# First guess of the query/key inverse norms on ScalarE, and one Newton step in place of three

## The chip, the core and the metric

The kernel runs on one core of one Trainium2 chip. A core has a matrix engine (TensorE, PE here), a vector engine (VectorE, DVE), an engine for activation functions (ScalarE, ACT), GpSimd (POOL) and a sync engine (SP) that here only issues DMAs. Each runs its own instruction stream in order; streams wait for one another by semaphores. The metric is the time of one execution on the device in microseconds (us), as the median of several runs.

## The reference

An input of 4 batches x 1024 tokens x 128 features is normalised; a grouped-query attention branch ("a") and a two-layer local-attention branch are computed from it, and both are added to the input. The part that the change touches is the normalisation of queries and keys in the local attention, which happens in each of the two layers, with 8 heads of 64:

```python
def l2norm(t):
    return t / jnp.clip(jnp.linalg.norm(t, axis=-1, keepdims=True), 1e-12)

def _layer(x, wqkv, qs, ksc, wo, lg, lb, w1, b1, w2, b2):
    h = shift_token(x)
    q, k, v = jnp.split(h @ wqkv, 3, axis=-1)
    q, k, v = (to_heads(q), to_heads(k), to_heads(v))
    q = l2norm(q) * qs
    k = l2norm(k) * ksc
    q, k = rotary_xpos(q, k)
    o = local_attention(q, k, v)
    ...

x = L0_attn_x
xn = _layernorm(x, axis=-1)
x = x + _L0_attn_ref(xn, ...) + _L0_ffn_ref(xn, ...)
```

## The kernel before

The program is written by hand for each engine: the order of the instructions on an engine is the order of the code, and every wait is a semaphore count. Nothing is scheduled by a tool. It loops over 4 batches; in a batch comes the group-attention branch, then layers l = 0 and 1 of the local-attention branch. Features lie on partitions, tokens on columns, in two chunks c of 512 tokens.

In a layer, 8 tiles of 128 query or key features are made for each chunk (`query_key`, L593). ACT copies each out of PSUM as `raw` and squares it into `sq` (`raw_tile`, L982). SP exchanges rows of `raw` into `rot` by DMA. DVE forms the rotary products and their sum (`rotate`, L1249, and `rotated`, L1236). PE sums the squares of a head over its features (`sum_squares`, L598), ACT copies the sums (`copy_sums`, L1174), and PE turns them (`turn_sums`, L876, the product at L880), so that the 16 norms of a token lie along its row: 64 numbers a partition for a chunk.

DVE then takes the inverse roots (`norms`, L1424, by `inv_root`, L322): a floor of 1e-24 read from PSUM, a guess made on the bits of the number, three Newton steps of three instructions, and a split of the result for the keys into three bf16 parts. Each instruction waits for the one before through the semaphore `vector_step` (`link`). PE turns the parts (`turn_norms`, L884, product at L888), ACT copies them (`copy_norms`, L1047, at L1050), and PE spreads them (`spread_norms`, L892, product at L898) for `scale` (L1438), by which DVE multiplies the keys. Query norms are applied later, as a scale inside ACT's exponentials.

What is queued where: in layer l, while chunk 1 is made, DVE comes to `norms(0)` after the second tile of chunk 1; ACT comes to `copy_norms(l, 0)` after the fifth raw tile; PE comes to `turn_norms(0)` after the fifth product of chunk 1, so the products behind it wait there. `norms(1)` follows on DVE the last key scaling of chunk 0, in layer 0 also the two products of the branch's layer norm (L1372). On PE the scores of the first two windows (L750 and L758) stand ahead of `turn_norms(1)`. Then `window_attention` begins: DVE takes maxima (L1324) and multiplies them by query norms (L1326), ACT takes exponentials (L1058, L1064), PE turns and weighs, and after window 7's scores a product of the first heads follows (L805).

ACT can run a function only with the table set loaded that holds it. Loads stand as instructions of their own in its stream; here one is asked for at the start of a batch (L1147, a set with both logarithm and exponential), and the others are put in by the compiler where a function is not in the loaded set. In layer 1 the set for Gelu is loaded until the first exponential of `window_probs` (L1058).

Of the kernel before, what the change touches and what calls it, by code (L numbers as in the profile page):

```python
# [16 lines left out]

# [1 line left out]

# [7 lines left out]
ALU = mybir.AluOpType  # L29
ACT = mybir.ActivationFunctionType  # L30
AX_X = mybir.AxisListType.X

P = 128
# [3 lines left out]
CHUNKS = T // CH  # L37
# [5 lines left out]
HID = 341  # L43
HID_T = [(0, 128), (128, 128), (256, HID - 256)]
EPS = 1e-5

A_QUARTERS = 4
A_W = T // A_WIN // A_QUARTERS
# [63 lines left out]
def program(nc, x, wa, wo, wf1, wf2, wvr, vec, wb, wob, w1, w2, tabs, ident, center, ones, sum_heads, cbf, out):  # L112
    ctx = ExitStack()
    with ctx:
        def sb(name, shape, dt=F32):
            return ctx.enter_context(nc.sbuf_tensor(name, shape, dt))
# [3 lines left out]
        def sem(name, each=0):  # L120

            s = ctx.enter_context(nc.semaphore(name))
            each_batch[s.num] = each
            return s

        def at(b, s, n):

            return b * each_batch[s.num] + n
# [7 lines left out]
        bias = sb("bias", [P, V_N])  # L136
# [7 lines left out]
        ones_s = sb("ones_s", [P, P])  # L144
        sum_s = sb("sum_s", [P, 2, 32])
        eps_s = sb("eps_s", [P, 1])
        inv_norm = sb("inv_norm", [P, CHUNKS, TPC, 4, 4])
        CB = cbf.shape[1]
        cbf_s = sb("cbf_s", [P, CB], BF16)
# [52 lines left out]
        nw = sb("nw", [P, 4, 64])  # L202
# [6 lines left out]
        bank = ctx.enter_context(nc.psum_tensor("bank", [P, 8, 512], F32))  # L209
# [12 lines left out]
        setup_p = sem("setup_pool")  # L222
# [23 lines left out]
        side_free = sem("keys_scaled_aside", 16)  # L246
        sums_turned = sem("sums_of_squares_turned", 4)
        rot_rdy = [sem(f"rows_exchanged{s}", 256) for s in range(4)]
        rsp_rdy = sem("norms_split", 4)
        rt_full = sem("norms_turned", 4)  # L250
        rt_rdy = sem("norms_copied", 4)
# [107 lines left out]
        with nc.Block() as block:  # L359
# [18 lines left out]
            @block.gpsimd  # L378
            def _(pool):

                pool.memset(vS[0:64, 0, :], 0.0).then_inc(setup_p, 1)
                pool.memset(xT[:, 0:1], 0.0).then_inc(setup_p, 1)
                pool.memset(eps_s[:, :], EPS).then_inc(setup_p, 1)
                pool.memset(hTz[:, 0:A_WIN], 0.0).then_inc(setup_p, 1)

            @block.tensor
# [85 lines left out]
        with nc.Block() as block:  # L472
# [507 lines left out]
            def _(act):  # L980
                for b in range(BATCH):
# [65 lines left out]
                    def copy_norms(l, c):  # L1047

                        act.wait_ge(rt_full, at(b, rt_full, l * CHUNKS + c + 1))
                        act.activation(rT[:, c, :], bank[0:24, 6 + c, 0:256].bitcast(BF16), ACT.Copy).then_inc(rt_rdy, 1)  # L1050

                    def window_probs(l, t):

                        act.wait_ge(win_max, at(b, win_max, on(l, t) + 1))
                        if b or on(l, t) >= 2:
                            act.wait_ge(win_turned, at(b, win_turned, 2 * (on(l, t) - 1)))
                        for h in range(4):
                            ins = act.activation(prob[:, t % 2, 0, h, :], s_bank[t % 2][:, 0, h * P:(h + 1) * P],  # L1058
                                                 ACT.Exp, bias=negb[:, t % 2, 0, h:h + 1],
                                                 scale=query_norm(t)[:, h, 0:1],  # L1060
                                                 accum_out=sumb[:, t % 2, 0, h:h + 1])
                        ins.then_inc(win_exp, 1)
                        for h in range(4):
                            ins = act.activation(prob[:, t % 2, 1, h, :], s_bank[t % 2][:, 1, h * P:(h + 1) * P],  # L1064
                                                 ACT.Exp, bias=negb[:, t % 2, 1, h:h + 1],
                                                 scale=query_norm(t)[:, h, 1:2])
                        ins.then_inc(win_exp, 1)
# [105 lines left out]
                    for l in range(LAYERS):  # L1173
                        def copy_sums(c):  # L1174

                            act.wait_ge(ss_done, at(b, ss_done, (l * CHUNKS + c + 1) * 2))
                            act.activation(ss[:, c, :], bank[:, 4 + c, :], ACT.Copy).then_inc(sums_copied, 1)

                        if l:
                            for k in range(B_QK):  # L1180
                                raw_tile(l, 0, k)
                        for k in range(B_QK):
                            raw_tile(l, 1, k)
                            if k == 0:
                                copy_sums(0)
                            if k == 4:
                                copy_norms(l, 0)
                            i = values_use(l, k)
                            act.wait_ge(mm_full, at(b, mm_full, i + 1))
                            if l:  # L1190
                                act.wait_ge(win_heads, at(b, win_heads, on(l, 0)))
                            act.activation(vB[:, k, :], bank[:, i % RING, :], ACT.Copy)\
                               .then_inc(drained[i % RING], 1)
                            if l == 0 and k == 5:
                                layernorm("a_ln")
                        if l == 0:
                            ln_root("a_ln")
                        copy_sums(1)
                        window_attention(l)
                        a_hidden(l, 0)  # L1200
                        i = USE0[f"ln{l}"]
# [14 lines left out]
                        for c in range(CHUNKS):  # L1216
                            for f, (s, w) in enumerate(HID_T):
                                i = ffn_use(l, c, 2 * f + 1)
                                n = (l * CHUNKS + c) * 3 + f
# [12 lines left out]
            def _(dve):  # L1232
                link = linker(dve, v_link)
                for b in range(BATCH):
# [186 lines left out]
                           .then_inc(drained[i % RING], 1)  # L1421
                    for l in range(LAYERS):
                        vl = V_L + l * VL_N
                        def norms(c):  # L1424

                            dve.wait_ge(sums_turned, at(b, sums_turned, l * CHUNKS + c + 1))
                            y = inv_norm[:, c, :, :, :].rearrange("p t k e -> p (t k) e")
                            inv_root(dve, link, bank[:, 4 + c, :].rearrange("p (t e) -> p t e", e=32)[:, :, 0:4], 1e-24,
                                     ALU.max, 64, y)
                            y = inv_norm[:, c, :, :, 0:2]  # L1430
                            r_ = nw[:, 2, 0:32].rearrange("p (t k e) -> p t k e", t=TPC, k=4)
                            part = [rsp[:, c, :, 8 * m:8 * (m + 1)].rearrange("p t (k e) -> p t k e", k=4) for m in range(3)]
                            link(dve.tensor_copy(part[0], y))
                            link(dve.tensor_tensor(r_, y, part[0], ALU.subtract))
                            link(dve.tensor_copy(part[1], r_))
                            dve.tensor_tensor(part[2], r_, part[1], ALU.subtract).then_inc(rsp_rdy, 1)
# [8 lines left out]
                        if l:  # L1445
                            for k in range(B_QK):
                                turn_tile(l, 0, k)
                        for k in range(B_QK):
                            if k == 2:
                                norms(0)  # L1450
                            if k >= 6:
                                scale(0, k - 6)
                            turn_tile(l, 1, k)
                        scale(0, 2)
                        rotated(l, 1, B_QK - 1)
                        scale(0, 3)
                        if l == 0:
                            layernorm("a_ln")
                        norms(1)
# [204 lines left out]
```

## Time and profile before

| | us |
|---|---|
| three runs | 1174.39, 1174.98, 1177.10 |
| median | 1174.98 |
| the profiled execution | 1177.56 |
| its span, first to last instruction | 1175.8 |
| PE busy, weight loads apart | 1007.5 (86%) |
| DVE busy | 854.0 (73%) |
| ACT busy | 741.3 (63%) |
| POOL busy | 114.5 (10%) |

The profile is of one execution. "Busy" says how long an engine had an instruction in work, not that it set the pace; matmuls are pipelined, so a busy PE is not a PE at its peak. Idle time stands in the timelines in square brackets, with the instruction that ended it. A chain view follows the execution back from its last instruction, at each step to whatever released it.

### The profile page before, as it was taken

To read this page: it belongs to the slowest core of one execution; us is meant where nothing else is said; L and a number is where in the kernel's file an instruction comes from. 1 tells how busy PE (TensorE), PEld (TensorE's weight loads), DVE (VectorE), ACT (ScalarE), POOL (GpSimd) and SP (SyncE) were. 2 spreads that over 40 slices of the span, in tenths; PEclk is the share of its full clock that TensorE was granted. 3 is DMA by queue.
4 is the path that set the end of the run, shared out by engine and by line. 5 is a ranking of instruction groups with operands and counts; after the bars stand their busy time and mean duration, and the time that the engine had idled before them with its cause. 6 is when DMAs were issued, how large, how long until landed. Compare 5 with 4: busy or idle time off the path is not lost.

```text
span 1175.8 us, 24493 instructions
## 1 busy us (share of the span) xinstructions
PE 1007.5 (86%) x9350; PEld 545.9 (46%) x9422; DVE 854.0 (73%) x1842; ACT 741.3 (63%) x1672; POOL 114.5 (10%) x116
## 2 busy tenths in 40 slices
PE   3999799779999798968899878987898997997797
PEld 3653553255464264326457346333635534532552
DVE  5779965985677885788566897588857789549853
ACT  0477775587357695649635668565854767756673
POOL 1200110011210020002040002000204001100110
PEclk9999899989989999988998989997999998999899
DMA  7013201320002400240010330033000123012300
GB/s 300 20 52 112 51 1 54 108 52 19 19 20 91 121 2 1 99 112 2 19 37 2 117 95 2 0 117 95 2 18 20 47 91 77 1 36 103 73 19 19
DMA packets 38148, 65.44 MB, mean 56 GB/s; under 512 B 5392, under 2 KB 18320, under 8 KB 36112
## 3 DMA queue, kind: packets, MB, share of 16 engines
q1 hardware_dynamic: 36880, 61.77, 17.0%
q10 hardware_dynamic: 1152, 2.10, 0.5%
q8 instruction: 76, 1.25, 0.4%
q14 instruction: 40, 0.33, 0.1%
HBM read 12.47 MB, written 2.10 MB: 12 GB/s over the span
## 4 chain that ended last, share of the span: by engine, by line
PE 55%; DVE 17%; ACT 15%; issue 7%; DMA 2%; POOL 1%; SPq 0%; POOLq 0%; DVEq 0%; ACTq 0%
PE bank L557 28%; ACT prob L1058 6%; ACT prob L1064 4%; PE bank L644 3%; DVE qk L1246 3%; DVE ps_ L1271 3%; PE bank L772 3%; PE bank L758 3%; PE bank L843 3%; PE bank L631 2%; PE bank L788 2%; PE bank L805 2%; DMA rot<-raw 2%; PE bank L660 2%; PE bank L869 1%
## 5 line engine op out<-in xcount | busy, mean ns | idle before, releaser
L546 POOL TENSOR_TENSOR prob<-prob,recb 128x512 f32<-128x512 f32 x64 | 66.5, 1039 | 867.8 <-DVE recb L1347 867.8
L557 PE MATMUL bank<-hTz,wb_s 128*128 128x512 f32 x256 | 130.4, 612 | 0.0
L1058 ACT ACTIVATE prob<-bank,negb,inv_norm 128x128 f32<-128x128 f32 x256 | 121.4, 583 | 1.3 <-DVE negb L1326 1.2
L989 ACT ACTIVATE raw<-bank,vec_s 128x512 f32<-128x512 f32 x128 | 88.2, 689 | 37.5 <-PE bank L557 21.7
L1064 ACT ACTIVATE prob<-bank,negb,inv_norm 128x128 f32<-128x128 f32 x256 | 105.1, 606 | 0.0
L1271 DVE TENSOR_TENSOR ps_<-rot,tab_s 128x512 f32<-128x512 f32 x128 | 87.5, 684 | 22.2 <-DMA rot<-raw 22.1
L557 PE MATMUL bank<-hTz,w_s 128*128 128x512 f32 (+1 forms) x192 | 87.8, 602 | 12.1 <-DVE hTz L1372 12.1
L1267 DVE TENSOR_TENSOR pc<-raw,tab_s 128x512 f32<-128x512 f32 x128 | 87.3, 682 | 10.9 <-ACT raw L989 10.8
L1324 DVE TENSOR_REDUCE negb<-bank 128x8 f32<-128x1024 f32 x64 | 78.0, 1219 | 17.3 <-PE bank L758 17.0
L1246 DVE TENSOR_TENSOR qk<-pc,ps_ 128x512 f32<-128x512 f32 x128 | 87.3, 682 | 0.0
L772 PE MATMUL bank<-ident_s,prob 128*128 128x128 f32 x512 | 78.7, 297 | 6.4 <-POOL prob L546 6.2
L1058 ACT ACTIVATION_READ_ACCUMULATOR prob<-bank,negb,inv_norm 128x1 f32 x256 | 81.9, 332 | 0.0
L993 ACT ACTIVATE sq<-bank 128x512 f32<-128x512 f32 x128 | 76.3, 596 | 7.6 <-PE bank L605 7.5
L758 PE MATMUL bank<-qk 64*64 64x128 f32 (+1 forms) x2048 | 81.0, 299 | 0.0
L1226 ACT ACTIVATE vS<-bank,bias 128x512 f32<-128x512 f32 (+1 forms) x48 | 32.9, 686 | 74.1 <-PE bank L557 74.1
L758 PEld LDWEIGHTS bank<-qk 64*64 64x64 f32 x2048 | 63.8, 149 | 32.5 <-issue 32.5
L1492 DVE SCALAR_TENSOR_TENSOR oT<-bank,bias,vS 128x512 f32<-128x512 f32 (+1 forms) x48 | 36.0, 749 | 54.0 <-ACT vS L1226 54.0
L557 PE MATMUL bank<-wb_s,hTz 128*128 128x512 f32 x128 | 73.6, 658 | 0.0
L557 PEld LDWEIGHTS bank<-hTz,wb_s 128*128 128x128 f32 x256 | 47.0, 195 | 53.6 <-issue 51.3
L788 PE MATMUL bank<-probT,vS 128*64 128x64 f32 x1024 | 66.3, 228 | 5.9 <-issue 5.9
L772 PEld LDWEIGHTS bank<-ident_s,prob 128*128 128x128 f32 x512 | 59.7, 150 | 16.1 <-POOL prob L546 9.5
L788 PEld LDWEIGHTS bank<-probT,vS 128*64 128x64 f32 x1024 | 52.6, 137 | 26.5 <-issue 20.5
(165 smaller groups left out, 1969.3 us busy)
## 6 DMA issues: line engine op xcount, KB each, us to landing
rot<-raw SPq DMA_DIRECT2D x256, 128.0 KB, 2.0
vS<-vB SPq DMA_DIRECT2D x24, 512.0 KB, 5.6
vS<-vB SPq DMA_DIRECT2D x8, 384.0 KB, 7.3
xn_tok<-x SPq DMA_DIRECT2D x4, 512.0 KB, 4.2
tab_s<-tabs SPq DMA_DIRECT2D x1, 2048.0 KB, 20.3
qk<-x SPq DMA_DIRECT2D x4, 512.0 KB, 3.9
out<-qk SPq DMA_DIRECT2D x8, 256.0 KB, 2.3
wb_s<-wb SPq DMA_DIRECT2D x1, 1536.0 KB, 15.9
```

The costliest lines, as they stand in the source:

```text
L557: mm = pe.matmul(bank[0:m, i % RING, 0:n], lhs, rhs, start=(q == 0), stop=(q == len(parts) - 1))
L758: mm = pe.matmul(dst[64 * half:64 * half + 64, g, (h + 1) * P - w:(h + 1) * P], qk[r, h, q0:q0 + 64], qk[r, 4 + h, q0 + 64 - w:q0 + 64], s ...
L772: mm = pe.transpose(turn_bank[g][:, h * P:(h + 1) * P], prob[:, t % 2, g, h, :], ident_s[:, :])
L788: mm = pe.matmul(head_bank[1][64 * g:64 * g + 64, h * P + 64 * half:h * P + 64 * half + 64], v, probT[:, t % 2, g, h, 64 * half:64 * half ...
L989: act.activation(raw[:, jb % 4, :], bank[:, i % RING, :], ACT.Identity, scale=vec_s[:, g:g + 1]).then_inc(raw_rdy, 1)
L993: act.activation(sq[:, jb % 4, :], bank[:, i % RING, :], ACT.Square)\
L1058: ins = act.activation(prob[:, t % 2, 0, h, :], s_bank[t % 2][:, 0, h * P:(h + 1) * P], ACT.Exp, bias=negb[:, t % 2, 0, h:h + 1], scale=qu ...
L1064: ins = act.activation(prob[:, t % 2, 1, h, :], s_bank[t % 2][:, 1, h * P:(h + 1) * P], ACT.Exp, bias=negb[:, t % 2, 1, h:h + 1], scale=qu ...
L1246: dve.tensor_tensor(qk[:, qk_tile(k), cc(c)], pc[:, j % 2, :], ps_[:, j % 2, :], ALU.add).then_inc(sum_rdy, 1)
L1267: dve.tensor_tensor(pc[:, j % 2, :], raw[:, jb % 4, :], ct, ALU.mult)
L1271: dve.tensor_tensor(ps_[:, j % 2, :], rot[:, jb % 4, :], st, ALU.mult).then_inc(prod_rdy, 1)
L1324: link(dve.tensor_reduce(b_, s_bank[t % 2].rearrange("p g (h k) -> p g h k", h=4), AX_X, ALU.max, negate=True))
```

## The change

The floor becomes a step of its own on DVE (`floor_sums`), placed one tile earlier in the first chunk and ahead of the two layer-norm products in the second chunk of layer 0. ACT makes the first guess from the floored sums: the logarithm of 2^16 times the sum, then the exponential of minus half of it with a bias that takes the 2^16 back out (`guess_norms`). It does so after the fourth raw tile of chunk 1, and after `copy_sums(1)`. DVE waits for the guess, does one Newton step and the same split. In layer 1 the table set with logarithm and exponential is asked for ahead of the first raw tile. POOL sets one more constant at the start.

```diff
+                pool.memset(root_s[:, :], 0.5 * math.log(NORM_SCALE)).then_inc(setup_p, 1)
...
+                    def guess_norms(l, c):
+
+                        n = l * CHUNKS + c + 1
+                        act.wait_ge(sums_floored, at(b, sums_floored, n))
+                        act.activation(log_n[:, c, :], floor[:, c, :], ACT.Ln, scale=NORM_SCALE).then_inc(guess_log, 1)
+                        act.wait_ge(guess_log, at(b, guess_log, n))
+                        act.activation(inv_norm[:, c, :, :, :].rearrange("p t k e -> p (t k e)"), log_n[:, c, :], ACT.Exp,
+                                       bias=root_s[:, 0:1], scale=-0.5).then_inc(guessed, 1)
...
                         if l:
+                            act.preload_act_table_set("natural_log_exp_and_others")
                             for k in range(B_QK):
                                 raw_tile(l, 0, k)
                         for k in range(B_QK):
                             raw_tile(l, 1, k)
                             if k == 0:
                                 copy_sums(0)
+                            if k == 3:
+                                guess_norms(l, 0)
                             if k == 4:
                                 copy_norms(l, 0)
...
                         copy_sums(1)
+                        guess_norms(l, 1)
                         window_attention(l)
...
+                        def floor_sums(c):
+
+                            dve.wait_ge(sums_turned, at(b, sums_turned, l * CHUNKS + c + 1))
+                            v = floor[:, c, :].rearrange("p (a e) -> p a e", e=4)
+                            dve.tensor_scalar(v, bank[:, 4 + c, :].rearrange("p (t e) -> p t e", e=32)[:, :, 0:4], 1e-24,
+                                              None, ALU.max).then_inc(sums_floored, 1)
+
                         def norms(c):
 
-                            dve.wait_ge(sums_turned, at(b, sums_turned, l * CHUNKS + c + 1))
-                            y = inv_norm[:, c, :, :, :].rearrange("p t k e -> p (t k) e")
-                            inv_root(dve, link, bank[:, 4 + c, :].rearrange("p (t e) -> p t e", e=32)[:, :, 0:4], 1e-24,
-                                     ALU.max, 64, y)
+                            dve.wait_ge(guessed, at(b, guessed, l * CHUNKS + c + 1))
+                            y = inv_norm[:, c, :, :, :].rearrange("p t k e -> p (t k e)")
+                            step, slope = nw[:, 2, 0:64], nw[:, 3, 0:64]
+                            link(dve.tensor_tensor(step, y, y, ALU.mult))
+                            link(dve.scalar_tensor_tensor(slope, step, -0.5, floor[:, c, :], ALU.mult, ALU.mult))
+                            link(dve.scalar_tensor_tensor(y, slope, 1.5, y, ALU.add, ALU.mult))
...
                         for k in range(B_QK):
+                            if k == 1:
+                                floor_sums(0)
                             if k == 2:
                                 norms(0)
...
                         scale(0, 3)
+                        floor_sums(1)
                         if l == 0:
                             layernorm("a_ln")
                         norms(1)
```

How the instructions stand, by engine. First DVE in layer 0, around the inverse roots of the first chunk, before (`nw` is the scratch tile, `inv_norm` the result):

```order
L1271 TENSOR_TENSOR ps_<-rot,tab_s 128x512 [waits rows_exchanged0]
L1267 TENSOR_TENSOR pc<-raw,tab_s 128x512 [waits raw_copied,rotated]
L1246 TENSOR_TENSOR qk<-pc,ps_ 128x512 [waits rotary_products]
L1271 TENSOR_TENSOR ps_<-rot,tab_s 128x512 [waits rows_exchanged1]
L328 TENSOR_SCALAR nw<-bank 128x64 [waits sums_of_squares_turned]
L329 TENSOR_SCALAR inv_norm<-nw 128x64 [waits vector_step]
L331 TENSOR_TENSOR nw<-inv_norm 128x64 [waits vector_step]
L332 SCALAR_TENSOR_TENSOR nw<-nw 128x64 [waits vector_step]
L333 SCALAR_TENSOR_TENSOR inv_norm<-nw,inv_norm 128x64 [waits vector_step]
```

The last three rows come twice more, and the split follows. The same place now, with its own line numbers:

```order
L1293 TENSOR_TENSOR ps_<-rot,tab_s 128x512 [waits rows_exchanged0]
L1450 TENSOR_SCALAR floor<-bank 128x64 [waits sums_of_squares_turned]
L1289 TENSOR_TENSOR pc<-raw,tab_s 128x512 [waits raw_copied,rotated]
L1268 TENSOR_TENSOR qk<-pc,ps_ 128x512 [waits rotary_products]
L1293 TENSOR_TENSOR ps_<-rot,tab_s 128x512 [waits rows_exchanged1]
L1458 TENSOR_TENSOR nw<-inv_norm 128x64 [waits norms_first_guess]
L1459 SCALAR_TENSOR_TENSOR nw<-nw,floor 128x64 [waits vector_step]
L1460 SCALAR_TENSOR_TENSOR inv_norm<-nw,inv_norm 128x64 [waits vector_step]
L1464 CAST rsp<-inv_norm 128x4x8 [waits vector_step]
```

Between `floor` and the Newton step there are now the three rotary instructions of a tile, and the Newton step waits for ACT (`norms_first_guess`); the split begins with the CAST.

ACT in layer 1, from the last values tile of chunk 1 to the first exponentials, before (`vS<-bank` is `copy_sums(1)`, `rT<-bank` is `copy_norms`):

```order
L989 ACTIVATE raw<-bank,vec_s 128x512 [waits rotary_products,product_ready]
L993 ACTIVATE sq<-bank 128x512 [waits squares_summed]
L1192 ACTIVATE vB<-bank 128x512 [waits window_heads_ready,product_ready]
L1177 ACTIVATE vS<-bank 128x512 [waits squares_summed]
L1050 ACTIVATE rT<-bank 24x512 [waits norms_turned]
L1058 ACT_TABLE_LOAD [waits window_probs_turned]
L1058 ACTIVATE prob,sumb<-bank,negb,inv_norm 128x128 [waits window_maxima_ready]
L1058 ACTIVATE prob,sumb<-bank,negb,inv_norm 128x128 x3
```

The same place now:

```order
L998 ACTIVATE raw<-bank,vec_s 128x512 [waits rotary_products,product_ready]
L1002 ACTIVATE sq<-bank 128x512 [waits squares_summed]
L1213 ACTIVATE vB<-bank 128x512 [waits window_heads_ready,product_ready]
L1195 ACTIVATE vS<-bank 128x512 [waits squares_summed]
L1065 ACTIVATE log_n<-floor 128x64 [waits sums_of_squares_floored]
L1067 ACTIVATE inv_norm<-log_n,root_s 128x64 [waits norms_log]
L1059 ACTIVATE rT<-bank 24x512 [waits norms_turned]
L1076 ACTIVATE prob,sumb<-bank,negb,inv_norm 128x128 [waits window_probs_turned,window_maxima_ready]
```

The logarithm and the exponential stand ahead of the norms' copy, and the table load has left this place. It is found where ACT goes from layer 0's last Gelu tiles (`vS<-bank,bias`) to layer 1, before:

```order
L1226 ACTIVATE vS<-bank,bias 128x512 [waits bank1_drained,product_ready]
L1226 ACTIVATE vS<-bank,bias 85x512 [waits bank3_drained,product_ready]
L989 ACTIVATE raw<-bank,vec_s 128x512 [waits rotary_products,product_ready]
L993 ACTIVATE sq<-bank 128x512 [waits squares_summed]
L989 ACTIVATE raw<-bank,vec_s 128x512 [waits rotary_products,product_ready]
```

And now:

```order
L1248 ACTIVATE vS<-bank,bias 128x512 [waits bank1_drained,product_ready]
L1248 ACTIVATE vS<-bank,bias 85x512 [waits bank3_drained,product_ready]
L1198 ACT_TABLE_LOAD
L998 ACTIVATE raw<-bank,vec_s 128x512 [waits rotary_products,product_ready]
L1002 ACTIVATE sq<-bank 128x512 [waits squares_summed]
L998 ACTIVATE raw<-bank,vec_s 128x512 [waits rotary_products,product_ready]
```

The load stands between the last Gelu and the first raw tile. In all there are 40 loads in ACT's stream before, and 40 now.

## Rows read from the trace of the kernel before

**Rows 1.** The page, part 4: shares of the chain that ended last, by engine.

```profile
PE 55%; DVE 17%; ACT 15%; issue 7%; DMA 2%; POOL 1%; SPq 0%; POOLq 0%; DVEq 0%; ACTq 0%
```

**Rows 2.** Groups of instructions, DVE, by form: busy us, mean ns, idle before.

```profile
L331 DVE TENSOR_TENSOR nw<-inv_norm 128x64 f32<-128x64 f32 x48 | 10.8, 225 | 1.7
```

**Rows 3.** Timeline (start us, us, what, idle before), DVE, batch 1, layer 0.

```profile
382.62 0.22 DVE L328 TENSOR_SCALAR nw<-bank 128x64 f32<-128x64 f32 x1
...
403.23 0.21 DVE L328 TENSOR_SCALAR nw<-bank 128x64 f32<-128x64 f32 x1
...
406.81 1.22 DVE L1324 TENSOR_REDUCE negb<-bank 128x8 f32<-128x1024 f32 x1
```

**Rows 4.** Timeline, ACT, the same stretch.

```profile
383.65 0.60 ACT L1192 ACTIVATE vB<-bank 128x512 f32<-128x512 f32 x1
...
407.38 0.59 ACT L1050 ACTIVATE rT<-bank 24x512 bf16<-24x512 bf16 x1 [6.69 <-PE bank L888]
408.27 0.46 ACT L1058 ACTIVATE prob<-bank,negb,inv_norm 128x128 f32<-128x128 f32 x1 [0.30 <-DVE negb L1326]
```

**Rows 5.** Timeline, PE, the same stretch.

```profile
404.46 1.10 PE L758 MATMUL bank<-qk 64*64 64x128 f32 x32
406.95 0.40 PE L888 MATMUL bank<-cbf_s,rsp 128*24 128x128 bf16 x4 [1.38 <-DVE rsp L1436]
```

**Rows 6.** Timeline, ACT and PE, batch 3, layer 0, first chunk.

```profile
954.51 0.60 ACT L1192 ACTIVATE vB<-bank 128x512 f32<-128x512 f32 x1
...
957.94 0.39 PE L888 MATMUL bank<-cbf_s,rsp 128*24 128x128 bf16 x4 [1.82 <-DVE rsp L1436]
```

**Rows 7.** Timeline, DVE, batch 1, layer 1, first chunk.

```profile
500.80 0.21 DVE L328 TENSOR_SCALAR nw<-bank 128x64 f32<-128x64 f32 x1
```

**Rows 8.** Timeline, ACT, batch 1, layer 1.

```profile
499.30 0.60 ACT L1192 ACTIVATE vB<-bank 128x512 f32<-128x512 f32 x1
...
525.76 0.59 ACT L1050 ACTIVATE rT<-bank 24x512 bf16<-24x512 bf16 x1 [7.65 <-PE bank L888]
526.36 1.28 ACT L1058 ACT_TABLE_LOAD   x1
527.66 0.46 ACT L1058 ACTIVATE prob<-bank,negb,inv_norm 128x128 f32<-128x128 f32 x1
```

**Rows 9.** Timeline, PE, batch 1, layer 1: the stall, and scores later.

```profile
504.51 0.56 PE L888 MATMUL bank<-cbf_s,rsp 128*24 128x128 bf16 x4 [3.61 <-DVE rsp L1436]
...
520.73 1.98 PE L758 MATMUL bank<-qk 64*64 64x64 f32 x32
```

**Rows 10.** Timeline, PE and ACT, batch 3, layer 1, second chunk.

```profile
1094.90 0.39 PE L888 MATMUL bank<-cbf_s,rsp 128*24 128x128 bf16 x4 [0.18 <-DVE rsp L1436]
...
1097.23 0.46 ACT L1058 ACTIVATE prob<-bank,negb,inv_norm 128x128 f32<-128x128 f32 x1
```

**Rows 11.** Timeline, ACT, batch 1, where layer 0 ends and layer 1 begins.

```profile
476.26 0.68 ACT L1226 ACTIVATE vS<-bank,bias 85x512 f32<-85x512 f32 x1 [1.03 <-PE bank L557]
477.37 0.69 ACT L989 ACTIVATE raw<-bank,vec_s 128x512 f32<-128x512 f32 x1 [0.42 <-PE bank L557]
...
482.52 0.69 ACT L989 ACTIVATE raw<-bank,vec_s 128x512 f32<-128x512 f32 x1 [1.85 <-PE bank L557]
```

**Rows 12.** Groups of instructions, ACT, by form.

```profile
L1213 ACT ACT_TABLE_LOAD x8 | 10.3, 1283 | 0.1
...
L1019 ACT ACTIVATE oT<-bank 128x256 f32<-128x256 f32 x16 | 6.3, 397 | 9.4 <-PE bank L678 9.4
...
L1123 ACT ACTIVATE oT<-oT 128x512 f32<-128x512 f32 x8 | 4.5, 619 | 0.0
```

**Rows 13.** The chain in order of time: start us, us, what.

```profile
436.18 3.43 PE bank L805 x8
...
555.61 3.44 PE bank L805 x8
```

**Rows 14.** Windows, PE: us, busy us, TensorE clock, DMA share, GB/s.

```profile
505.00:506.00 1.00, 1.00 (x2) 0.50 0.00 0
```

More of the change, by code:

```diff
@@ L20 @@
+import math
 from contextlib import ExitStack
@@ L45 @@
 EPS = 1e-5
+NORM_SCALE = 2.0 ** 16
 A_QUARTERS = 4
@@ L146, in program @@
         eps_s = sb("eps_s", [P, 1])
+        root_s = sb("root_s", [P, 1])
+        floor = sb("floor", [P, 2, 64])
+        log_n = sb("log_n", [P, 2, 64])
         inv_norm = sb("inv_norm", [P, CHUNKS, TPC, 4, 4])
@@ L248, in program @@
         rot_rdy = [sem(f"rows_exchanged{s}", 256) for s in range(4)]
+        sums_floored = sem("sums_of_squares_floored", 4)
+        guess_log = sem("norms_log", 4)
+        guessed = sem("norms_first_guess", 4)
         rsp_rdy = sem("norms_split", 4)
```

## The prediction, made before the changed kernel had been run

> **What bounds the kernel now.** I read the chain that ended last first: no engine has it alone, PE holds 55% of it, DVE 17% and ACT 15% [rows 1]. So the question is where in the chain the changed instructions sit. The inverse roots are taken 16 times: 4 batches, 2 layers, 2 chunks of 512 tokens. I therefore read the timelines of DVE, ACT and PE around one of each kind (batch 1), and looked at the other batches for what differs.
>
> In each of the 16 places DVE runs 15 small steps (floor, integer guess, nine Newton steps, four for the split into bf16 parts), each waiting for the one before. A Newton step takes 225 ns and 35 ns pass before it, 0.26 us [rows 2]. The block of 15 lasts 3.58 us (403.23 to 406.81) [rows 3]. Who waits for it differs by place. First chunk: PE's turn of the norms (L888) stands ahead of all further products in PE's queue, and PE idles before it 1.82 us in batch 3's layer 0 and 3.61 us in batch 1's layer 1 [rows 6, 9]. Second chunk, layer 0: PE has finished the first scores and idles 1.38 us before L888 [rows 5], ACT copies the result and then waits for the maxima, which DVE makes behind the same block [rows 3, 4]. Second chunk, layer 1: there ACT copies the norms at 525.76, loads a table set for 1.28 us and starts the first exponential at 527.66 [rows 8]. All four are on the chain.
>
> What follows doesn't depend on how the place was reached: from the first exponential to the early output product (L805) it is 27.91 us in layer 0 (408.27 to 436.18) and 27.95 in layer 1 (527.66 to 555.61) [rows 4, 8, 13]; the other six lie between 27.7 and 28.2. So I take what is gained before the first exponential as gained at the end.
>
> **What is removed and added on DVE.** The guess and six of nine Newton steps go: 0.23 + 6 x 0.26 = 1.79 us. The floor moves forward and no longer makes the next step wait: I count 0.14 in place of 0.25 (between 0.07 and 0.25). What stands between the guess and the end of the split is 3.58 - 0.25 - 1.79 = 1.54 us.
>
> **What is added on ACT.** A Ln and an Exp on 64 columns. Neither is in the trace. A copy of 256 columns takes 0.40 us [rows 12], one of 512 takes 0.60 [rows 4], so 0.8 ns a column; an Exp of 512 takes 0.62 [rows 12], so 0.26 at 64; a bias from a tile makes the 0.60 of 512 columns 0.68 [rows 11], so 0.34 for the Exp. With three hand-overs of 0.03 a pair is 0.70 us. Bounds: 0.40, the time of the one copy of 256 columns [rows 12], and 1.1, two of the 0.46 us of 128 columns [rows 8] with the hand-overs doubled; I stay near the lower half because 64 columns are fewer than either. The bounds move only the first of the four places below, by 4 x 0.3 up or 4 x 0.4 down. ACT does the pair only when it comes to it, and that decides place by place.
>
> Layer 0, first chunk: ACT comes to the pair where the copy of the fourth values tile starts, 383.65 [rows 4]; the guess is there at 384.35, but DVE stands ready from 382.62 [rows 3]. DVE waits 1.7 us, then needs 1.54: 385.89, against 382.62 + 3.58 = 386.20. Gain **0.31**. Batches 0 and 2 read alike. In batch 3 ACT is less late (954.51): 954.51 + 0.70 + 1.54 + 0.08 for the last step's tail gives 956.83, against a PE that starts at 957.94 and is released 0.04 before [rows 6]. Gain **1.07**. Together 3 x 0.31 + 1.07 = 2.0.
>
> Layer 0, second chunk: the floor stands before two products of the layer norm, ACT is idle (6.69 us before 407.38) [rows 4], so the guess is made beside these products. DVE gains 3.58 - 1.54 - 0.14 = 1.90. ACT's copy can come forward by PE's idle time only, 1.38 [rows 5], to 406.00, the exponential behind it to 406.50; by the maxima it would be 406.37. Gain 408.27 - 406.50 = 1.77, I take **1.75**; four times, 7.0.
>
> Layer 1, first chunk: ACT reaches the pair at 499.30, so the guess is there at 500.00 [rows 8]; DVE comes at 500.80 + 0.14 [rows 7]. No wait: **1.90**, four times 7.6. PE's stall shrinks from 3.61 [rows 9] to 1.7.
>
> Layer 1, second chunk: with the table set in place the exponential can follow the copy directly, 0.50 after its start instead of 1.90: gain **1.40** in batches 1 and 2, where PE's scores end last and the shorter block itself gives nothing. In batches 0 and 3 PE waits 0.18 for the split [rows 10], so 1.58. Sum 2 x 1.40 + 2 x 1.58 = 6.0.
>
> **The table load that is moved.** It now stands where layer 1 begins, after the last Gelu (476.26 + 0.68 = 476.94). It takes 1.28, so the first raw tile comes at 478.24 instead of 477.37, 0.87 late, and so do the two behind it; then ACT has 1.85 us of idle time until 482.52 [rows 11]. Cost nothing; without that cover it would be 0.87 x 4 = 3.5. The next instruction starts 0.02 us behind a load in the row [rows 8]. The Trainium skill (ScalarE: Activation LUTs, What ACT_TABLE_LOAD costs) puts 1.38 us of draining beside the 1.28 of a load, 2.66 in all; by that the tile would be 2.25 late, 0.40 more than the idle time, and the sum smaller by 1.6; the trace decides for 1.28. Delays of ACT's copies by the pair in the first chunks (0.70) fall into the time in which ACT and PE wait for L888 anyway (PE's 3.61 us in layer 1 [rows 9], 1.82 in batch 3's layer 0 [rows 6], of which 1.7 and 0.75 are left); I count nothing, and if that cover is gone in layer 0, 0.7 x 4 = 2.8. The extra memset of POOL is in the setup: nothing.
>
> **Sum.** 2.0 + 7.0 + 7.6 + 6.0 = 22.6 us. The profiled execution took 1177.56 us (span 1175.8): 1155.0. The median of the three runs is 1174.98, 2.6 lower: **1152.4, I say 1152.5**.
>
> **The rivals.** (A) PE's clock comes back as well. Behind the stall of 3.61 the granted clock reads 0.50, the 1.2 GHz level [rows 14], and later in that layer 32 score matmuls take 1.98 us [rows 9] where layer 0's take 1.10 [rows 5]. If the shorter stalls spare these spells: two groups of scores in each of batches 1 and 2, 4 x 0.88 = 3.5, and up to 1.0 behind each of five stalls (layer 1 and batch 3's layer 0), 5.0: 1144. Against it: an idle time of only 1.82 us [rows 6] was also followed by 0.50, and 1.7 is left. The Trainium skill (TensorE: Matmul & The Clock Gate, Part 1) says that throttled is the default state and that activity releases it; a PE that idles less would by that rule keep 2.4 GHz more often. The batch 3 row doesn't bear that out for an idle time of this length.
>
> (B) Less arrives. Either the first chunks' gain (2.0 + 7.6) is taken back by waits for the rotation's transfers in the second half: 1162; or slow spells fall on scores that were fast, 2 x 0.88 in up to six layers, 10.6 at most: 1163. For it: the spells lie differently in each batch. Against the first: these transfers are issued from tiles that PE makes behind L888, so they move with it.
>
> (C) Slower than before: Ln and Exp are served from different table sets, as in this kernel's layer norm, where a load of 1.28 stands before each of the two (the second of them in [rows 12]). Then a pair costs 0.70 + 2.57, in ACT's queue, with DVE waiting in all 16 places: 41.1, less at most 12 x 0.9 (the lead of the guess in layer 1's first chunk) = 30.3 late, against 22.6: 1183 or more. It decides from a pair of (22.6 + 10.8) / 16 = 2.1 us over mine. Against it: the built program holds 40 loads before and after and none in a pair.
>
> (D) No change: DVE is not on the path in either chunk and the load is hidden; the idle times of PE and ACT exclude it.
>
> **How the numbers follow.** Forecast (gain 17 to 27) 0.60; A beyond that 0.15; B (gain 3 to 17) 0.19; C 0.02; D 0.03; another slowdown 0.01. The range leaves out the far ends of A and B: 1144 to 1162. The measurement can tell about 0.2%, 2.3 us: faster 0.94, within 0.2% 0.03, slower 0.03.
>
> **What would show it.** DVE's block from first Newton step to the next work near 1.54; in layer 0's first chunk DVE waiting some 1.5 us for ACT's Exp; PE's idle before L888 in the first chunk near 0.75 (batch 3, layer 0) and 1.7 (layer 1), none in the second chunks; no load before the first exponential of layer 1, one at its start with ACT idle still left before the fourth raw tile. Wrong if a pair exceeds 1.1 us, if ACT waits at its pair for the floor, or if 27.9 no longer holds from the first exponential on.

## The result and the profile after

The changed kernel takes **1139.87 us** in the median of four runs (1138.71 to 1141.94), the kernel before 1176.04 in the same comparison (four runs, 1174.39 to 1177.26): a ratio of **0.9695, 95% interval 0.9675 to 0.9716**. The forecast was 1152.5 with a range of 1144 to 1162: the direction held, the time lies below the range. The profiled execution took 1138.71 us (span 1136.9) against 1177.56 (span 1175.8), so the spans differ by 38.9 us, the medians by 36.2, where the sum said 22.6.

Timeline of DVE after the change, batch 1, layer 0, first chunk (columns as in [rows 3], of which this is the counterpart). L1458 to L1460 are the one Newton step, L1467 ends the split:

```profile
371.06 0.22 DVE L1450 TENSOR_SCALAR floor<-bank 128x64 f32<-128x64 f32 x1
...
374.61 0.23 DVE L1458 TENSOR_TENSOR nw<-inv_norm 128x64 f32<-128x64 f32 x1 [1.52 <-ACT inv_norm L1067]
...
376.04 0.19 DVE L1467 TENSOR_TENSOR rsp<-nw,rsp 128x32 bf16<-128x32 f32 x1
376.15 0.68 DVE L1289 TENSOR_TENSOR pc<-raw,tab_s 128x512 f32<-128x512 f32 x1
```

From the Newton step to the next work it is 1.54 us, as forecast, and DVE waits 1.52 for the guess, as forecast ("some 1.5"). Timeline of ACT at the same place, against [rows 4]:

```profile
373.94 0.26 ACT L1065 ACTIVATE log_n<-floor 128x64 f32<-128x64 f32 x1
374.23 0.35 ACT L1067 ACTIVATE inv_norm<-log_n,root_s 128x64 f32<-128x64 f32 x1
374.48 0.58 ACT L1213 ACTIVATE vB<-bank 128x512 f32<-128x512 f32 x1
```

The pair takes 0.64 us (373.94 to the end of the exponential at 374.58; 0.70 forecast). Timeline of PE in batch 1, layer 1, against the stall of 3.61 in [rows 9]:

```profile
486.59 1.06 PE L614 MATMUL bank<-sq,sum_s 128*32 128x512 f32 x8
489.36 0.39 PE L897 MATMUL bank<-cbf_s,rsp 128*24 128x128 bf16 x4 [1.70 <-DVE rsp L1467]
489.68 1.12 PE L566 MATMUL bank<-wb_s,hTz 128*128 128x512 f32 x2
```

1.70 us of stall are left, as forecast, in all four batches, and 0.74 in layer 0. But the product behind it takes 1.12 us for two matmuls, and the windows (PE: us, busy us and instructions, clock, DMA share, GB/s) say why that matters: where [rows 14] had 0.50 behind the stall, this has full clock.

```profile
490.00:491.00 1.00, 1.00 (x3) 1.00 0.00 0
491.00:492.00 1.00, 1.00 (x4) 1.00 0.00 0
```

ACT's timeline where layer 1 begins and at its second chunk's norms, against [rows 11] and [rows 8]: the load stands behind the last Gelu copy, the first raw tile 0.01 us behind it, 0.96 of the 1.85 us of cover is left before the fourth raw tile, and the first exponential follows the copy of the norms without a load.

```profile
463.01 0.68 ACT L1248 ACTIVATE vS<-bank,bias 85x512 f32<-85x512 f32 x1 [1.03 <-PE bank L566]
463.71 1.28 ACT L1198 ACT_TABLE_LOAD   x1
465.00 0.69 ACT L998 ACTIVATE raw<-bank,vec_s 128x512 f32<-128x512 f32 x1
...
469.27 0.69 ACT L998 ACTIVATE raw<-bank,vec_s 128x512 f32<-128x512 f32 x1 [0.96 <-PE bank L566]
...
503.30 0.26 ACT L1065 ACTIVATE log_n<-floor 128x64 f32<-128x64 f32 x1 [1.59 <-DVE floor L1450]
...
508.51 0.59 ACT L1059 ACTIVATE rT<-bank 24x512 bf16<-24x512 bf16 x1 [4.58 <-PE bank L897]
509.00 0.43 ACT L1076 ACTIVATE prob<-bank,negb,inv_norm 128x128 f32<-128x128 f32 x1
```

**Where the 38.9 us went.** I cut each batch and layer at the turn of the sums (L880 before, L889 after), the turn of the norms (L888, L897), the first exponential and the early product, on the timelines. The last column is from one more profile of each kernel (the repeats below).

| stretch, all batches together | forecast gain | first pair of profiles | second pair |
|---|---|---|---|
| layer 0, turn of sums to turn of norms, first chunk | 2.0 | 32.03 to 29.94: 2.1 | 2.05 |
| layer 1, the same | 7.6 | 41.13 to 33.80: 7.3 | 7.4 |
| layer 0, from there to the first exponential | 7.0 | 86.27 to 76.12: 10.2 | 10.0 |
| layer 1, the same | 6.0 | 86.97 to 75.61: 11.4 | 10.4 |
| first exponential to early product | 0 | 222.50 to 219.63: 2.9 | 0.85 |
| everything else (group attention, feed-forward) | 0 | 706.90 to 701.80: 5.1 | 1.4 |
| sum | 22.6 | 38.9 | 32.0 |

The two first-chunk terms are right to 0.3 us. Apart from 1.0 us in batch 1 (told below), the surplus is in stretches where PE's instructions are the same before and after, and where its clock is not. The windows of half a microsecond added up, PE stood at the granted clock 0.50 (the 1.2 GHz level) for some 108 us of the execution before and 56 after (98 and 66 in the second pair).

### The profile page after: what moved, and what is told of

It is laid out like the page before. It is cut to its first block, busy times and chain, and to the rows that moved or that the text cites. A ratio compares the mean times of both kernels' runs of the same rounds, so it can differ in the third digit from the quotient of the medians.

```text
span 1136.9 us, 24414 instructions
## 1 busy us (share of the span) xinstructions
PE 990.5 (87%) x9350; PEld 538.7 (47%) x9422; DVE 827.5 (73%) x1730; ACT 747.4 (66%) x1704; POOL 114.5 (10%) x117
## 4 chain that ended last, share of the span: by engine, by line
PE 56%; DVE 16%; ACT 16%; issue 8%; POOL 1%; DMA 1%; SPq 0%; POOLq 0%; DVEq 0%; ACTq 0%
PE bank L566 27%; ACT prob L1076 6%; DVE qk L1268 4%; ACT prob L1082 4%; PE bank L767 4%; DVE ps_ L1293 4%; PE bank L653 3%; PE bank L781 3%; PE bank L852 3%; PE bank L640 2%; PE bank L797 2%; PE bank L814 2%; PE bank L669 2%; PE bank L759 1%; PE bank L878 1%
## 5 line engine op out<-in xcount | busy, mean ns | idle before, releaser
L566 PE MATMUL bank<-hTz,wb_s 128*128 128x512 f32 x256 | 126.7, 597 | 0.0
L1076 ACT ACTIVATE prob<-bank,negb,inv_norm 128x128 f32<-128x128 f32 x256 | 120.0, 565 | 0.0
L1082 ACT ACTIVATE prob<-bank,negb,inv_norm 128x128 f32<-128x128 f32 x256 | 103.5, 584 | 0.0
L1289 DVE TENSOR_TENSOR pc<-raw,tab_s 128x512 f32<-128x512 f32 x128 | 87.3, 682 | 10.4 <-ACT raw L998 10.3
L1076 ACT ACTIVATION_READ_ACCUMULATOR prob<-bank,negb,inv_norm 128x1 f32 x256 | 77.9, 314 | 0.0
L566 PE MATMUL bank<-wb_s,hTz 128*128 128x512 f32 x128 | 69.5, 625 | 0.0
L797 PEld LDWEIGHTS bank<-probT,vS 128*64 128x64 f32 x1024 | 52.6, 137 | 26.5 <-issue 20.5
## 6 DMA issues: line engine op xcount, KB each, us to landing
tab_s<-tabs SPq DMA_DIRECT2D x1, 2048.0 KB, 20.7
```

The lines of the kernel that those rows point to most:

```text
L566: mm = pe.matmul(bank[0:m, i % RING, 0:n], lhs, rhs, start=(q == 0), stop=(q == len(parts) - 1))
L797: mm = pe.matmul(head_bank[1][64 * g:64 * g + 64, h * P + 64 * half:h * P + 64 * half + 64], v, probT[:, t % 2, g, h, 64 * half:64 * half ...
L1289: dve.tensor_tensor(pc[:, j % 2, :], raw[:, jb % 4, :], ct, ALU.mult)
```

## The experiments

Theory, formed from the two traces: the instructions gained what the sum said, and the shorter stalls let PE keep its clock, which is worth the rest. Rival: the rest comes from the moved work itself (a longer block removed, a load less in the way), and the clock only follows.

**The load alone.** Kernel before, with one line more at the start of layer 1:

```diff
                         if l:
+                            act.preload_act_table_set("natural_log_exp_and_others")
                             for k in range(B_QK):
                                 raw_tile(l, 0, k)
```

> The kernel before with one part of the change alone: the table set is asked for at the start of layer 1, nothing else. Theory (parts add up, each as its own rows say): the first exponential of layer 1 follows the copy of the norms by 0.50 us in place of 1.90, 4 x 1.40 = 5.6 us, 1170.4 against 1176. Rival (the clock's slow spells fall where the work's timing happens to put them, and the 13.6 us beyond the forecast are of that kind): the shift by 1.4 us a layer moves the spells as well, and the total moves by several us more or less than 5.6, with no stall made shorter.

Measured: 1171.87 us (10 runs) against 1176.38 (19 runs), ratio 0.9976 (0.9955 to 0.9997). The norms' turn to the first exponential shrank from 2.33 to 0.92 in batch 1 and to 1.32 in the other three, 4.4 us in all where 5.6 were expected. ACT in batch 0, layer 1, shows what is late next:

```profile
240.24 0.59 ACT L1050 ACTIVATE rT<-bank 24x512 bf16<-24x512 bf16 x1 [5.49 <-PE bank L888]
241.13 0.46 ACT L1058 ACTIVATE prob<-bank,negb,inv_norm 128x128 f32<-128x128 f32 x1 [0.30 <-DVE negb L1327]
```

DVE's maxima, behind the long block, end last there. So the load is worth 1.40 a place only together with the shorter block; in the changed kernel it is 0.93 everywhere.

**The Newton steps alone.** Kernel before, its integer guess kept, one Newton step in place of three:

```diff
-            for _ in range(3):
+            for _ in range(steps):
...
-                                     ALU.max, 64, y)
+                                     ALU.max, 64, y, 1)
```

> The kernel before with the integer guess and one Newton step instead of three for the query and key norms: ScalarE has no part in it. Two Newton steps are left out of the computation. The block on DVE is 6 x 0.26 = 1.56 us shorter. Theory: first chunk of layer 0 3 x 1.08 + 1.56 (PE idles no longer than that), second 4 x 1.5, first chunk of layer 1 4 x 1.56, second 2 x 0.18: 17.4 us without any change of the clock, 1158.6. If shorter stalls also keep the clock up (the granted clock's half-speed spells behind the stalls of 3.61 us vanish where 2.05 us are left), another 5 to 12: 1147 to 1154.

Measured: 1156.18 us, ratio 0.9835 (0.9805 to 0.9865), 2.4 below the sum by instructions. PE's stalls in layer 1 fall to 1.77 to 2.06 us. Behind two of the four the clock still goes, as in this timeline and these windows of PE in batch 1, where two matmuls take 1.54 in place of 1.12:

```profile
497.77 0.39 PE L888 MATMUL bank<-cbf_s,rsp 128*24 128x128 bf16 x4 [2.06 <-DVE rsp L1436]
498.10 1.54 PE L557 MATMUL bank<-wb_s,hTz 128*128 128x512 f32 x2
```
```profile
499.00:500.00 1.00, 1.00 (x2) 0.50 0.00 0
```

**The clock alone.** Kernel before, with products that nobody reads filling PE's waits ahead of the turn of the norms; no semaphore and no dependence changes:

```diff
                         def turn_norms(c):
+                            for _ in range(((5, 0) if c else (4, 14))[l]):
+                                pe.matmul(bank[:, 6 + c, :], identb, amask[0], start=True, stop=True)
                             pe.wait_ge(rsp_rdy, at(b, rsp_rdy, l * CHUNKS + c + 1))
```

> The kernel before with bf16 products that nothing reads put into PE's waits ahead of the turn of the norms: 4 in the first chunk of layer 0, 14 in that of layer 1, 5 in the second chunk of layer 0. They fit into the idle times of 1.08, 3.61 and 1.38 us, so no wait gets shorter; only PE is busy in it. Theory (idle time of PE is what lets its clock fall): the half-clock spells behind the five stalls are gone, the total of 108.7 us at half clock falls by 17 or more, and the time falls by 5 to 12 us with every engine's work unchanged: 1164 to 1171. Rival (the spells' places are chance): the time stays within 2 us of before.

Measured: 1170.98 us (10 runs), ratio 0.995 (0.993 to 0.9971), 5.4 us less. PE's timeline and windows in batch 1, layer 1:

```profile
498.46 2.97 PE L887 MATMUL bank<-cbf_s 128*128 128x512 bf16 x13 [0.16 <-issue]
501.91 0.39 PE L890 MATMUL bank<-cbf_s,rsp 128*24 128x128 bf16 x4 [0.48 <-DVE rsp L1438]
502.23 1.13 PE L557 MATMUL bank<-wb_s,hTz 128*128 128x512 f32 x2
```
```profile
502.00:503.00 1.00, 1.00 (x6) 1.00 0.00 0
503.00:504.00 1.00, 1.00 (x3) 1.00 0.00 0
```

The turn comes no earlier (layer 1's stretch from layer 0's early product up to it is 273.87 us against 273.92; in layer 0 it is 32.7 us from the turn of the sums to it, in place of 32.0), and still the time falls: from the turn of the first chunk's norms to that of the second it is 73.8 us in layer 1 in place of 77.65, and in batch 3's layer 0 19.55 in place of 21.20. That is the clock by itself, and it speaks against the rival. Not all of the clock comes back: between the two turns of layer 1 some 20 us still stand at half clock, of 27 before.

**Repeats.** The two kernels once more, one profiled execution each, to see what of the difference stays.

> The kernel before once more, unchanged, for a second trace of it. Theory: half-clock spells again behind each stall of 3.6 us in layer 1 and 95 to 120 us of them in all. Rival (chance): places and total differ widely, down to the 56.5 us that the changed kernel shows.

> The changed kernel once more, unchanged, for a second trace. Theory (short idle times keep the clock): again no half-clock spell behind any of the four 1.70 us stalls, 50 to 70 us at half clock in all, and no rotation wait in batch 1's layer 0. Rival (the low figure of 56.5 us was chance): some stall of 1.70 us is followed by a spell and the total is near the 95 to 105 us of the kernel before.

Measured: 1175.35 and 1143.43 us. Layer 1's stalls of 3.33 to 3.61 and batch 3's of 1.77 in layer 0 are again followed by half clock, the stalls of 1.70 again by none. The 5.1 us of "everything else" shrink to 1.4, the 2.9 behind the first exponential to 0.85: most of these two was the draw of one execution.

**Three Newton steps behind ScalarE's guess.** The changed kernel with its step done three times:

```diff
+                            for _ in range(3):
                                 link(dve.tensor_tensor(step, y, y, ALU.mult))
...
```

> The changed kernel with three Newton steps instead of one: DVE's part is undone, ScalarE's guess and the moved load stay. DVE's block is 1.56 us longer and begins no earlier. Theory: PE's idle time ahead of the first chunk's turn goes from 0.74 to 2.3 us (layer 0) and from 1.70 to 3.26 (layer 1), 8 x 1.56 = 12.5; in the second chunks 0.5 of it is covered by the scores, 8 x 1.05 = 8.4; together 21 us, and with half-clock spells back behind the long stalls of layer 1 another 3 to 6: 1161 to 1167 against 1140. Rival (ScalarE's guess as such carries the gain): under 10 us lost.

Measured: 1166.41 us, ratio 0.9926 (0.9911 to 0.994): the two steps are worth 26.5 us. PE's stalls grow from 0.74 to 2.30 and from 1.70 to 3.25, 1.56 us for six instructions, so 0.26 each as in [rows 2]. PE behind the stall of batch 1, layer 1, and of batch 3, layer 0:

```profile
504.11 0.39 PE L897 MATMUL bank<-cbf_s,rsp 128*24 128x128 bf16 x4 [3.25 <-DVE rsp L1468]
504.43 1.13 PE L566 MATMUL bank<-wb_s,hTz 128*128 128x512 f32 x2
...
949.22 0.39 PE L897 MATMUL bank<-cbf_s,rsp 128*24 128x128 bf16 x4 [2.29 <-DVE rsp L1468]
949.54 1.98 PE L566 MATMUL bank<-wb_s,hTz 128*128 128x512 f32 x2
```

The longer stall kept its clock here and the shorter lost it. The length of a stall alone doesn't decide.

**Without the preload.** The changed kernel without its line `act.preload_act_table_set(...)`; the built program then holds 52 loads instead of 40, in layer 1 one before each Ln and one before each Exp.

> The changed kernel without the request for the table set at the start of layer 1. The built program then has 52 loads in place of 40: in layer 1 one before each logarithm and one before each exponential of the guess. It is the forecast's slower rival, in layer 1 alone. Theory: a pair takes 0.64 + 2 x 1.30 = 3.2 us there; first chunk: the guess comes at 489.3 on the trace's scale instead of 486.7, DVE is ready at 487.7, so 1.6 us late; second chunk: the pair is on the path with 2.6 more, of which up to 1.5 are hidden behind slow scores, 1.1 to 2.6. Four batches: 11 to 17 us, 1151 to 1157, more if the longer stall (3.3 us) brings the slow clock back (up to 1162).

Measured: 1158.57 us, ratio 0.9867 (0.9849 to 0.9884), 18.7 more than the changed kernel. ACT and PE in batch 1, layer 1, and PE's windows:

```profile
491.28 1.28 ACT L1065 ACT_TABLE_LOAD   x1
492.57 0.26 ACT L1065 ACTIVATE log_n<-floor 128x64 f32<-128x64 f32 x1
492.84 1.28 ACT L1067 ACT_TABLE_LOAD   x1
```
```profile
496.20 0.60 PE L897 MATMUL bank<-cbf_s,rsp 128*24 128x128 bf16 x4 [3.44 <-DVE rsp L1466]
```
```profile
496.00:497.00 1.00, 0.80 (x5) 0.55 0.29 113
497.00:498.00 1.00, 1.00 (x2) 0.50 0.40 150
```

Two loads make the guess 2.57 us later. The stall grows by 1.74, 7.0 us in four batches, and the clock goes behind each of the four: from this turn to the next layer 1 takes 78.0 us instead of 71.9, though only 0.7 of these 6.1 us is longer waiting at the second turn. Here the stalls come back and the clock's share of layer 1 is lost with them. With three Newton steps stalls nearly as long (3.25) lost it in one batch of four, so these two runs do not give one rule.

**The guess one raw tile earlier in layer 0**, where DVE waits 1.52 us for it:

```diff
-                            if k == 3:
+                            if k == 2 + l:
                                 guess_norms(l, 0)
```

> The changed kernel with the guess of the first chunk in layer 0 one raw tile earlier in ScalarE's queue. DVE waited 1.5 us for the guess there; the floor is ready before ScalarE comes to it. Theory: the wait falls to 0.1 or less, and PE's idle time of 0.74 us ahead of the turn is gained, 4 x 0.74 = 3.0 us: 1137. Rival (the copies and raw tiles behind the pair now come later and PE waits for them instead): within 1 us of the changed kernel's 1140.

Measured: 1139.42 us (1136.3 to 1141.46), no difference from the changed kernel. Yet the step did what it was to do: the stall of 0.74 is gone, and from the turn of the sums to that of the norms it is 6.57 us in place of 7.48, 3.7 in four batches. In the profiled execution (1139.23 us) it went here: in batch 0 the stretch up to the group attention's output, which comes before any edited instruction, took 95.98 us against 91.35, with a long spell at half clock. The other three runs have no profile, so for the median this is not shown. Windows of PE in this kernel, then in the changed kernel:

```profile
52.00:64.00 12.00, 11.78 (x147) 0.50 0.01 3
```
```profile
52.00:64.00 12.00, 11.84 (x237) 0.94 0.01 3
```

PE is busy in both and does 147 matmuls in one, 237 in the other.

**Unread products where the attention begins.** In the changed kernel the clock is still lost in nearly every layer while PE waits there for DVE and ACT (398.0 us is one place). This fills those waits:

```diff
                             n = side_n(l, c, k)
+                            if c:
+                                for _ in range(((3, 0, 4, 1), (3, 0, 3, 1))[l][k]):
+                                    pe.matmul(bank[:, 5, :], identb, amask[0], start=True, stop=True)
...
+                        if t == 2:
+                            for _ in range((3, 4)[l]):
+                                pe.matmul(bank[:, 5, :], identb, amask[0], start=True, stop=True)
                         if t >= 2:
                             pe.wait_ge(win_exp, at(b, win_exp, 2 * on(l, t - 1)))
```

> The changed kernel, with bf16 products whose result nobody reads put on TensorE ahead of its waits at the start of the window attention (ahead of the spreading of the second chunk's norms and ahead of the third tile's scores: 11 in layer 0, 11 in layer 1, in each of the four batches). In the changed kernel a spell of 3.4 to 6.8 us at the granted clock 0.50 begins at these waits in nearly every layer (398.0 and 510.5 us, for example) and 32 score matmuls then take 1.99 us instead of 1.10. Theory (what the clock costs is paid through idle TensorE, and unread products give it back): the spell at this place goes in most layers, the time from the first exponential to the early output product falls from 27.2 to 27.9 us by about 0.7, eight times 0.7 = 5.5 us: about 1134 us; between 1131 and 1137. Rival (the spells only move to a later place, or the stretch behind the first exponential is set by the exponentials and maxima, whatever TensorE's clock): within 1.5 us of the changed kernel's 1139.9.

> The same unread products in the version whose guess stands one raw tile earlier in layer 0 (it measured 1139.4 us, and its spans from the early output product to the turn of the norms were 0.9 us shorter in batches 1 to 3 and 3.7 us longer in batch 0, where a spell of 13.7 us at half clock lay in the first 64 us). Theory A (the earlier guess is worth 0.9 us a batch, 3.6 in all, and batch 0's spell was chance): 3.6 us below the version with the products alone, about 1130.5. Theory B (the earlier guess gives its gain back through the clock): within 1 us of the version with the products alone.

Windows and timeline of PE where the attention of batch 1, layer 0, begins, in the changed kernel and then with the products (the same score products come at 399.55 in one and at 404.20 in the other):

```profile
398.00:400.00 2.00, 1.30 (x10) 0.58 0.00 0
```
```profile
399.55 1.99 PE L767 MATMUL bank<-qk 64*64 64x128 f32 x32
```
```profile
401.00:403.00 2.00, 1.76 (x7) 1.00 0.18 38
403.00:405.00 2.00, 2.00 (x34) 1.00 0.00 0
```
```profile
404.20 1.10 PE L770 MATMUL bank<-qk 64*64 64x128 f32 x32
```

The products alone: 1138.7 us (1136.49 to 1144.96), ratio 0.9661 (0.9635 to 0.9688) to a kernel before of 1179.11 in this comparison. At the place the theory held: the first exponential to the early product fell from 219.6 to 214.3 us, 5.3 where 5.5 were expected. Whether the total fell is unclear: the ratio is 0.34% under the changed kernel's 0.9695, and the two intervals overlap. The profile is of the slowest of the five runs (1144.96); two spells of 13.7 us in the group attention of batches 0 and 2 cost more there than was won. Part of the gain also came back just ahead of the place, much as the rival has it: the stretch itself holds no half clock any more (34 us of it in the changed kernel), but in layer 1, between the two turns of the norms, half clock grew from 6.8 to 20.5 us, and from the first turn to the first exponential it is 79.0 us in place of 75.6. With the earlier guess too: **1133.59 us (1132.62 to 1139.29), ratio 0.9634 (0.9606 to 0.9661)**, the fastest kernel of the study, 5.1 below the products alone where 3.6 were expected; in its profile the long spells are absent (some 32 us at half clock), and layer 1's stretch ahead of the first exponential is 77.0 us, where the earlier guess without products has 74.8. Five runs each overlap, so the difference between these two is read as likely, not as measured to a microsecond.

## Why the prediction was wrong, step by step

**The cost of the instructions: right.** 0.26 us for a linked Newton instruction (0.26 by the run with three steps), 0.64 for the pair (0.70), 1.54 from guess to split (1.54), stalls of 0.74 and 1.70 (0.75 and 1.7), no wait in the second chunks (none), 1.40 a place for the load together with the block (2.33 to 0.93). One named sign of error did appear: in the eight second chunks ACT waits at its pair for the floor, 1.04 to 1.08 us in layer 0 and 1.59 in layer 1 (the row at 503.30 above), in the first chunks never. It cost nothing, since PE does not wait for the turn there; the sign was drawn too wide.

**The moved load: right.** It cost nothing; 0.96 us of its cover are left. The 1.38 us of draining which the Trainium skill (ScalarE: Activation LUTs, What ACT_TABLE_LOAD costs) puts beside a load don't appear: the load starts 0.02 us after the copy before it ended and the raw tile 0.01 after the load.

**The step that failed: the sum takes PE's clock as unchanged.** It stands in the prediction as rival A, at 0.15, argued down by one row, batch 3's stall of 1.82 us followed by half clock [rows 6]. That row is real, as PE's window in the kernel before shows:

```profile
959.00:960.00 1.00, 1.00 (x3) 0.50 0.00 0
```

It came back in two later profiles of that order (1.77 and 2.08), but 1.70 is not 1.82: none of the 20 stalls of 1.69 or 1.70 in the five profiles that have them was followed by half clock, while five of seven between 1.77 and 2.08 were, and all sixteen between 3.32 and 3.62. The run with three Newton steps forbids a rule by length (one of four stalls of 3.25, two of four of 2.30), so I give counts and no threshold. One row from one batch bore too much weight. The Trainium skill (TensorE: Matmul & The Clock Gate, Part 1: throttled is the default, activity releases it) pointed the other way and was set aside; the runs with unread products agree with it (1.00 behind the stalls in place of 0.50).

**What it was worth.** Rival A's price, 8.5 us, was close for its place: layer 1 between the two turns gained 5.75 us where 0.36 were forecast, and layer 0's batch 3 gained 1.7 more than batches 0 and 2, some 7 together. That the total is close is in part luck: A had 1.0 behind each stall and 3.5 in the scores of batches 1 and 2, but by batch layer 1 gained 1.0, 2.1, 3.4 and -0.7, since scores of batches 1 and 3 stand at half clock after the change. Rival A gave 1144; what it left out are the group attention and the stretch behind the first exponential, 8.0 us in one pair of profiles and 2.2 in the other. That "27.9 no longer holds" was named as a sign of error: read as in [rows 13], the 27.7 to 28.2 became 27.3 to 28.1, with 34 us at half clock in the eight stretches in place of 55 (41 in place of 48 in the second pair). How much of these two stretches the change causes stays open; the repeats say that most is draw.

**Also not foreseen: 1.0 us in batch 1, layer 0.** Before, the turn of the norms to that of the second chunk took 20.62 us there against 19.58 in batches 0 and 2, since DVE's products came later (PE waits 0.75 and 1.18 for them); it was 20.3 to 20.7 in the other three profiles of that order with three Newton steps, and is 18.1 in both of the changed kernel. It is 18.13 in the kernel before with one Newton step too, as in that run's other batches, and 19.22 in batches 1 and 2 alike with three steps behind ScalarE's guess. Its cause was not tested.

**The other rivals.** C's mechanism is real, by the run without the preload: two loads a pair and a stall of 3.44. It was worth 18.7 us, in layer 1 alone. B and D fell.

## What to carry to other kernels

A stall of TensorE is worth its length plus what its clock does afterwards: look at the granted clock behind each stall before costing its removal, and give that term a range, not a zero. Cheap unread products in a stall tell in one run what part is clock. And a gain of 3 us that every row confirms can vanish in the median where spells at half clock elsewhere differ between executions: judge such steps by the stretch, and total times by several runs.

## What the runs showed of the hardware

Products that nobody reads hold TensorE's granted clock at 1.00 through waits of 3.6 us (14 of them, of which the trace records 13, in 2.97 us), and the work behind them gains, 5.4 us in the kernel before. The spells at half clock lasted 3.4 to 13.7 us and begin at different places in executions of one kernel: from layer 1's early product to the group attention's output, the same instructions took 103.5 to 108.9 us over batches 1 to 3 of all profiles. Twelve microseconds in which PE reads as fully busy held 147 matmuls at 0.50 and 237 at 0.94: busy share does not show this loss, the clock column does.
